# Third transformer with 16-row heads and q expanded over two tiles; scan in rounds of twelve sequences, y copied one step later

### What does this kernel compute?

```python
# stage 2, forward and backward in time: D_INNER = 512, D_STATE = 64
def step(hst, ins):
    dt_t, B_t, C_t, x_t = ins
    dA = jnp.exp(dt_t[:, :, None] * A)
    hst = hst * dA + (dt_t * x_t)[:, :, None] * B_t[:, None, :]
    y_t = jnp.einsum('bds,bs->bd', hst, C_t)
    return (hst, y_t)

# stage 4: D = 256, H = 16, HD = 16, MLP = 1024
def attention(h, Wqkv, bqkv, Wproj, bproj):
    qkv = (h @ Wqkv + bqkv).reshape(B, L, 3, H, HD)
    q, k, v = jnp.moveaxis(qkv, 2, 0)
    attn = jax.nn.softmax(jnp.einsum('blhd,bmhd->bhlm', q, k) * HD ** (-0.5), axis=-1)
    out = jnp.einsum('bhlm,bmhd->blhd', attn, v).reshape(B, L, D)
    return out @ Wproj + bproj
...
h = layernorm(x, g1, be1) * (1.0 + scale_msa) + shift_msa
x = x + gate_msa * attention(h, Wqkv, bqkv, Wproj, bproj)
h = layernorm(x, g2, be2) * (1.0 + scale_mlp) + shift_mlp
x = x + gate_mlp * (jax.nn.gelu(h @ W1 + b1, approximate=False) @ W2 + b2)
```

### What was edited?

The scan's loop has 5 iterations of twelve sequences in place of 20 of three. ScalarE's first copy of y stands before step 7 of the tile and not before step 6. In layer 3 a head has 16 rows: q and k fill two tiles each, q is written four times over with four different row masks, v's tile is laid out with 64 columns a head, and the attention output has two tiles, so that the projection has half as many terms. The host's arrays stay padded: the weights are loaded padded into `hid`, and three engines copy the used columns to `wqkv`; the projection's weights and the biases are loaded in eight pieces each.

```diff
@@ scan
+    ROUND = 4 * HB
...
-            with eng.Fori(0, (SEQS - 1) // HB - 1) as g:
-                for q in range(HB):
-                    body(HB * g + (1 + q), False, False, (1 + q) % HB)
+            with eng.Fori(0, (SEQS - 1 - HB) // ROUND) as g:
+                for q in range(ROUND):
+                    body(ROUND * g + (1 + q), False, False, (1 + q) % HB)
...
-                            if j == BEHIND and not (first and e < 2):
+                            if j == BEHIND + 1 and not (first and e < 2):
                                 take_y(k - 2, e)
@@ transformer
-    HR, dh = (DH2, DH2) if layer == 2 else (PADH, DH3)
+    HR, dh = (DH2, DH2) if layer == 2 else (DH3, DH3)
...
+    LEAD = HR * (PT - 1)
...
-        vt = sb("v", [P, VT, VW]) if layer == 2 else sb("v", [P, VT, H, HR + HALF])
+        vt = sb("v", [P, VT, VW]) if layer == 2 else sb("v", [P, VT, LEAD + H * HALF])
...
+                def unpadded():
+                    sp.dma_start(hid[:, 0:6, :].rearrange("p (c n) m -> p c (n m)", c=FC),
+                                 io["Wqkv3"].rearrange("(c p) m -> p c m", p=P)).then_inc(s["wqkv_in"], 16)
+                    for a in range(2):
+                        for j in range(4):
+                            to = slice(HALF * a + HR * j, HALF * a + HR * (j + 1))
+                            of, at = slice(PADH * j, PADH * j + HR), VEC["bq3"][0] + a
+                            sp.dma_start(bias[to, 0:11], io["vecs"][of, at:at + 11]).then_inc(s["bias_in"], 16)
+                    for a in range(2):
+                        for j in range(4):
+                            to = slice(HALF * a + HR * j, HALF * a + HR * (j + 1))
+                            sp.dma_start(wo[to], io["Wo3"].rearrange("(t a j w) m -> a j w t m", a=2, j=4, w=PADH)[a, j, 0:HR]
+                                         ).then_inc(s["wo_in"], 16)
...
+            def columns_of(n):
+                return (wqkv[:, :, VW * n:VW * (n + 1)].rearrange("p c (h d) -> p c h d", d=HR),
+                        hid[:, 0:6, :].rearrange("p (c n) (h w) -> p c n h w", c=FC, w=PADH)[:, :, n, :, 0:HR])
@@ gpsimd (the same on scalar with columns_of(1) after deviation1(0),
@@         and on vector with columns_of(0) between centre1(0, 0) and scale1(0))
+                if layer == 3:
+                    pool.wait_ge(s["wqkv_in"], 16)
+                    pool.tensor_copy(*columns_of(2)).then_inc(s["wv"], 1)
@@ tensor
-                                vt[:, 2 * b + kb, head, HR * (1 - v):HR * (1 - v) + HALF]
+                                vt[:, 2 * b + kb, HALF * head + LEAD - HR * v:HALF * (head + 1) + LEAD - HR * v]
...
                 pe.wait_ge(s["wqkv_in"], 16)
+                if layer == 3:
+                    for n in "qkv":
+                        pe.wait_ge(s["w" + n], 1)
@@ vector
                             for v in range(PT):
-                                op = dve.tensor_scalar(qf[:, m, v, :], bank, vec[:, at:at + 1],
+                                op = dve.tensor_scalar(qf[:, m, v, :], bank, bias[:, 2 * m:2 * m + 1],
                                                        rows_of[:, v:v + 1], ALU.add, ALU.mult)
```

More of the change, by code:

```diff
@@ L1661, in transformer @@
         rows_of = sb("rows", [P, PT])
+        bias = sb("bias", [P, 12])
         mb = [keep["mb"], sb("mb1", [P, PAIR, NMOD])]
@@ L1675, in transformer @@
         norm1 = Jobs([("mean1", "v", 1), ("var1", "a", 1)], 2, base=4)
-        s = {n: sem(n) for n in ("wqkv_in wo_in w1_in w2_in ones ident zero rows x_in vec_b vec_n "
+        s = {n: sem(n) for n in ("wqkv_in bias_in wq wk wv wo_in w1_in w2_in ones ident zero rows x_in vec_b vec_n "
                                  "qkv_mm qkv_v qkv_a job_mm job_v job_a ln_mm ln_v ln_a "
@@ L1710, in _ @@
                 load(0, 0)
-                weights(wqkv, f"Wqkv{layer}")
-                weights(wo, f"Wo{layer}")
+                if layer == 2:
+                    weights(wqkv, "Wqkv2")
+                    weights(wo, "Wo2")
+                else:
+                    unpadded()
                 weights(w1, f"W1{layer}")
@@ L1755, in project @@
                                 else:
-                                    out = ps[:, qkv.bank(name), 0:H * dh]
-                                    w = wqkv[:, k, 2 * VW:3 * VW].rearrange("p (h w) -> p h w", w=HR)[:, :, 0:dh]
+                                    out, w = ps[:, qkv.bank(name), 0:VW], wqkv[:, k, 2 * VW:3 * VW]
                                 mm = pe.matmul(out, h1[:, k, t * P:(t + 1) * P], w, start=(k == 0), stop=(k == FC - 1))
@@ L1860, in slot @@
                     if first(i):
-                        pe.wait_ge(s["wo_in"], 16)
+                        pe.wait_ge(s["wo_in"], 16 if layer == 2 else 128)
                     wait(pe, s["o_done"], TILES * (i + 1))
@@ L1930, in take_v @@
                             else:
-                                to, of = vt[:, t, :, HR:HR + dh], bank[:, 0:H * dh].rearrange("p (h w) -> p h w", w=dh)
+                                to, of = (a.rearrange("p (h w) -> p h w", h=H)[:, :, 0:HR] for a in (vt[:, t, LEAD:], bank[:, 0:VW]))
                             act.copy(to, of).then_inc(s["qkv_a"], 1)
@@ L1935, in _ @@
                 deviation1(0)
+                if layer == 3:
+                    act.wait_ge(s["wqkv_in"], 16)
+                    act.copy(*columns_of(1)).then_inc(s["wk"], 1)
                 take_v(0)
@@ L1979, in take_qk @@
                         elif name[0] == "q":
-                            at = VEC["bq3"][0] + m
                             for v in range(PT):
-                                op = dve.tensor_scalar(qf[:, m, v, :], bank, vec[:, at:at + 1],
+                                op = dve.tensor_scalar(qf[:, m, v, :], bank, bias[:, 2 * m:2 * m + 1],
                                                        rows_of[:, v:v + 1], ALU.add, ALU.mult)
@@ L1986, in take_qk @@
                         else:
-                            at = VEC["bk3"][0] + m
-                            op = dve.tensor_scalar(kf[:, m, :], bank, vec[:, at:at + 1], None, ALU.add)
+                            op = dve.tensor_scalar(kf[:, m, :], bank, bias[:, 4 + 2 * m:5 + 2 * m], None, ALU.add)
                         op.then_inc(s["qkv_v"], 1)
@@ L2060, in _ @@
                 centre1(0, 0)
+                if layer == 3:
+                    dve.wait_ge(s["wqkv_in"], 16)
+                    dve.tensor_copy(*columns_of(0)).then_inc(s["wq"], 1)
                 scale1(0)
                 vectors(1)
+                if layer == 3:
+                    dve.wait_ge(s["bias_in"], 128)
                 take_qk(0, slice(0, 2 * MT))
@@ L2097, in slot @@
                             if layer == 3:
-                                at = VEC["bv3"][0] + tile
-                                op = dve.tensor_scalar(to, of, vec[:, at:at + 1], None, ALU.add)
+                                op = dve.tensor_scalar(to, of, bias[:, 8 + 2 * tile:9 + 2 * tile], None, ALU.add)
                             else:
```

### What did one profiled run look like?

How to read it: one execution, slowest core, us unless ns; L and a number is a source line. 1 busy time by engine, 2 the same in 40 slices (tenths; PEclk the granted TensorE clock), 3 DMA queues, 4 the chain that set the end, 5 groups by cost and what they waited for, 6 DMA issues and landing times. The chain is left out here.

```text
span 8305.2 us, 233928 instructions
## 1 busy us (share of the span) xinstructions
PE 7213.0 (87%) x94400; PEld 3879.0 (47%) x94400; DVE 6337.9 (76%) x5597; ACT 5946.5 (72%) x8090; POOL 1364.6 (16%) x799
## 2 busy tenths in 40 slices
PE   7999588888888888888888888887989999989998
PEld 5444344444444444444444444444444444445554
DVE  2555599999999999999999999997444544546554
ACT  2555599999999999999999999995233544445554
POOL 0000132222222222222232322231000000000000
PEclk9999798999988888999999988898999999999999
DMA  4666422222222222222222222223510000000000
GB/s 151 154 148 143 112 68 65 66 65 63 65 66 66 63 66 67 66 66 63 67 66 66 66 62 65 65 69 131 182 44 8 9 8 8 3 31 11 9 11 6
DMA packets 621179, 542.24 MB, mean 65 GB/s; under 512 B 490224, under 2 KB 528752, under 8 KB 606448
## 3 DMA queue, kind: packets, MB, share of 16 engines
q1 hardware_dynamic: 620032, 526.35, 21.8%
HBM read 380.72 MB, written 145.49 MB: 63 GB/s over the span
## 5 line engine op out<-in xcount | busy, mean ns | idle before, releaser
L1266 DVE TENSOR_TENSOR_SCAN s_h<-s_decay,s_h 128x1040 f32<-128x1040 f32 x2048 | 4618.2, 2323 | 166.8 <-ACT s_decay L1190 162.8
L1161 ACT COPY s_h<-s_pb 128x1024 f32<-128x1024 f32 x2048 | 2516.3, 1229 | 232.0 <-PE s_pb L1092 205.1
L1105 PE MATMUL s_py<-s_h,s_cz 128*32 128x128 f32 x32768 | 2516.7, 437 | 1.9 <-DVE s_h L1266 1.9
L1190 ACT ACTIVATE s_decay<-s_pa 128x1024 f32<-128x1024 f32 x2048 | 2177.2, 1063 | 56.8 <-issue 44.4
L1077 PE MATMUL s_pa<-s_dl,s_al 18*128 18x64 bf16 x32768 | 912.7, 198 | 705.4 <-ACT s_decay L1190 564.2
L1105 PEld LDWEIGHTS s_py<-s_h,s_cz 128*32 128x32 f32 x32768 | 1057.3, 126 | 460.5 <-issue 4.7
L1077 PEld LDWEIGHTS s_pa<-s_dl,s_al 18*128 18x128 bf16 x32768 | 662.8, 98 | 1029.5 <-ACT s_decay L1190 907.7
L1092 PEld LDWEIGHTS s_pb<-s_ul,s_bl 18*128 18x128 bf16 x16384 | 494.5, 97 | 1071.3 <-ACT s_h L1161 859.1
L1092 PE MATMUL s_pb<-s_ul,s_bl 18*128 18x128 bf16 x16384 | 870.9, 229 | 70.4 <-issue 54.4
L1233 POOL TENSOR_TENSOR s_h<-s_h,s_one 128x64 f32<-128x64 f32 x384 | 715.2, 1863 | 723.5 <-DVE s_h L1266 723.5
L1221 POOL TENSOR_TENSOR s_cz<-s_cl,s_one 128x128 f32<-128x128 f32 x256 | 318.8, 1245 | 2762.1 <-PE s_py L1105 2750.4
(11 more groups left out here) (218 smaller groups left out, 5977.0 us busy)
## 6 DMA issues: line engine op xcount, KB each, us to landing
s_bl<-B SPq DMA_DIRECT2D x1024, 72.0 KB
s_ul<-U SPq DMA_DIRECT2D x1024, 72.0 KB
s_dl<-D SPq DMA_DIRECT2D x1024, 72.0 KB
s_al<-A SPq DMA_DIRECT2D x256, 144.0 KB
D<-p_dp SPq DMA_DIRECT2D x64, 384.0 KB, 6.5
U<-p_up SPq DMA_DIRECT2D x64, 384.0 KB, 5.6
B<-p_bz SPq DMA_DIRECT2D x144, 128.0 KB, 2.2
SZ<-p_sz SPq DMA_DIRECT2D x16, 1024.0 KB, 5.1
```

Source lines behind the costliest of these rows:

```text
L1105: mm = pe.matmul(py[e % 2][QR * q:QR * q + QR, 0:P], cz[e % 2][:, l * P + QR * q:l * P + QR * q + QR], states, start=(l == 0), stop=(l == ...
L1161: act.copy(out, pb[:].rearrange("p b t d -> p d b t")).then_inc(bu_done, 1)
L1190: act.activation(decay[(STEPS * e + 2 * z + j) % RING][:, :, 1:W], pa[j % 2][:], ACT.Exp).then_inc(exp_done, 1)
L1266: dve.tensor_tensor_scan(seg, decay[(STEPS * e + 2 * z + j) % RING][:].rearrange("p d w -> p (d w)"), seg, 0.0, ALU.mult, ALU.add).then_in ...
```

### How long did it take before?

| what | value |
|---|---|
| median of three runs | 8310.11 us |
| the profiled execution, its span | 8306.97 us, 8305.2 us |
| busy over the span: TensorE, VectorE, ScalarE, GpSimd | 87%, 76%, 72%, 16% |
| scan, window 1150 to 5950 us (4800 us): TensorE, VectorE, ScalarE busy | 4075, 4543, 4241 us |
| end of layer 2 and layer 3, window 7200 to 8305 us: the same | 997, 612, 575 us |
| granted TensorE clock in these two windows | 0.90, 0.97 |
| ScalarE waiting for TensorE before the first y copy, 1200 to 4200 us | 83.5 us in 161 waits |
| ScalarE waiting for "issue" before the exponential, same window | 36.0 us in 12 waits |
| fetched by the two instruction queues | 12.99 and 2.90 MB, for 233928 instructions |

### What was predicted before the run?

VectorE was taken to pace the scan, with 166.8 us idle to win. Turns 70, short waits 35 and layer 3 13 sum to 118 us: 8310 - 118 = 8192, put at 8195 us, range 8155 to 8245.

### Did it help?

The edit saved 1.6% of the run time.

| | before | after |
|---|---|---|
| median | 8307.85 us (8304.43 to 8311.34, 4 runs) | 8170.95 us (8168.74 to 8177.42, 4 runs) |
| the profiled execution's span | 8305.2 us | 8168.5 us |
| granted TensorE clock over the span | 0.923 | 0.948 |
| VectorE idle before the scan instruction | 166.8 us | 33.7 us |

The ratio is 0.9836, with a 95% interval of 0.9819 to 0.9854: 136.9 us less. The predicted 8195 us was 24 us too high, inside its range.

The account below looks back on a forecast made before the run.

Parts of the forecast that it names:

- What bounds the scan: Scan: VectorE sets the pace, busy 4618.2 us; its 166.8 us idle, nearly all waiting for ScalarE's exponential, is the most available.
- The split into turns and short waits: Scan: VectorE's idle time divides into about 70 us at 15 removed loop turns and some 70 us of short waits.
- 15 turns of the loop: Scan loop: the long body takes away 15 of 20 turns, each costing VectorE 4.8 us, about 70 us.
- the moved copy: Scan tiles: copying y one step later saves ScalarE about 0.4 us a tile; 35 us of the short waits counted.
- A body fed worse: Scan loop: one further 3.16 us stall per sequence would cost 190 us, giving about 8380 us; chance of slower 0.04.
- Layer 3: Layer 3: halved projection, fewer k products, and savings in the first products and last unit give 13 us in all.
- The residual's end: Layer 3: stays at the projection's old end, as VectorE's nine writes take 6.6 us, not 4.39 for six.
- The first set of q, k and v products: Layer 3's start: the first set of q and k products gains 7 us, partly given back by three copies.
- from the residual to the MLP's first product: Layer 3, beside the norm's chain: about 0.9 us comes out per unit, 7 us in all.
- the k products removed behind the residual: Layer 3: k products of 3.60 us, x8, lie mostly beside the norm's chain; about 0.9 us per unit gained.
- the last unit alone: Layer 3's last unit, which has no q to write, gains 3.5 us.
- The copies at the start: Layer 3's start: three copies behind the load of the weights give back part of the 7 us gain; no size given.

### Why was the prediction right in its total and wrong in its parts?

**The main cause.** The kernel gained 136.9 us (8307.85 to 8170.95), of which 126.9 us lie in the scan, and one line did that: ScalarE's copy of y, one step later in the tile. With that line alone, loop and layer 3 as before, the kernel took 8176.75 us, 128.1 us less than the kernel before beside it (8304.83 us). Before, ScalarE waited 0.52 us in each tile for TensorE's last output product, and its tile took 18.13 us where VectorE's takes 18.06: the two ran in step, and every stall of ScalarE reached VectorE. With the copy moved, ScalarE's tile takes 17.28 us; it runs ahead until the ring of six decay tiles is full. Its lead over VectorE at the last step before a turn of the loop was 0.2 to 0.9 us before (3.8 us at the first) and is 10.0 to 10.2 us now, more than a turn takes, and VectorE scans 2048 times without a wait after the first.

**What bounds the scan.** It was predicted that VectorE sets the pace, that its idle time of 166.8 us is all that there is to win, and that ScalarE is as loaded. That held: idle time is all that went, and the scan's busy time hardly moved (4618.2 to 4624.4 us). But 33.7 of the 166.8 us are the one wait at the start, which is still there; 133.1 us could be won, and all of them were.

**The split into turns and short waits: the step that failed.** It was predicted that 15 turns of the loop at 4.8 us give 70 us, and that the moved copy gives 35 of some 70 us of short waits. The loss at a turn was taken as fixed, to be removed only with the turn. It is not: the stall on ScalarE stays (3.56 us, "issue", in one turn of the run with the moved copy alone) and is hidden by the lead. So the copy alone was worth 128.1 us and not 35, and the twelve-sequence rounds, worth 89.8 us alone (8215.04 us), add nearly nothing to it: the copy alone gives 128.1 us and the whole scan with both gained 126.9 us.

**Where luck helped the total.** The idle time before the change was 33.7 us at the start, 102.9 us at the 19 turns with the short waits right behind them, and 30.2 us elsewhere. The prediction's 70 us of short waits counted the start among them, and some of the waits behind the turns; half of that amount, 35 us, came out near the 30.2 us that were there, all of which went. The 15 turns were put too low, at 70 us: the run with the rounds alone shows 82.7 us for them. And the 20.2 us at the four turns that are left were not counted at all, though the lead took them away. Taken in this order, rounds first, the terms come out in the right size: on top of the rounds the moved copy is worth 44.1 us with layer 3 (8215.04 to 8170.95), an estimated 37 to 41 without it. In the other order the rounds are worth nothing. The sum of 105 us against 126.9 us is right in size, but not because each part has a gain of its own.

**The test of the lead.** With three spare copies put in front of the moved y copy, the kernel took 8269.41 us: ScalarE's tile took 17.9 to 18.2 us, nearly VectorE's 18.06, its lead before a turn was 0.0 to 2.0 us from the second turn on, and each turn cost VectorE 4.2 us again, while no waits were left between the turns. So the order of the operations alone does not bring the gain; ScalarE's spare time does. With the same spare copies and rounds of twelve it took 8183.46 us, mostly as there are 15 turns fewer to lose at: the lead before the last three turns was 2.3 to 3.8 us, and VectorE still lost 1.3 to 3.5 us at each of them. The length of the round matters where ScalarE has little time to spare.

**The turn as a stall.** The Trainium skill, page "Runtime: NRT & Kernel Launch", section "Instruction fetch mechanics", says that a taken branch whose target is not in the window of pages at hand forces a fetch before execution goes on. The trace agrees with a stall at each turn, of 2.3 to 3.5 us on ScalarE before the change and 3.1 to 3.6 us after; that it is a fetch is not shown by any run here. The same section gives this as a reason to unroll; here a body four times as long was worth 89.8 us without a lead and about nothing with one.

**A body fed worse (the way to a slower time).** A further stall in every sequence of the long body was named as the risk. It didn't come: with the rounds alone the kernel was 89.8 us faster, and the trace has the stall only at the four turns.

**Layer 3.** 13 us were predicted, and the traces before and after give 6.7 us; layer 3 changed alone gave 6.9 us by the times (8297.91 us, ratio 0.999, 0.998 to 1.0) and 2.8 us in its one trace. Three steps of it held. The residual's end stayed where it was: from the last attention output to it are 10.6 to 10.7 us before and 10.3 to 10.6 us after, since VectorE's nine writes take the place of the halved projection. The first set of q, k and v products fell from 19.2 to 12.5 us, about 7 us as predicted. And from the residual to the MLP's first product, where 0.9 us a unit was to come out, 14.0 us became 12.0 to 13.7 us.

What failed is what came next. The prediction put the k products removed behind the residual at 8 instructions and 3.60 us; 16 fell away there (156 to 140), an estimated 7.2 us at the same 0.45 us each. TensorE then idled 3.7 to 5.1 us before the MLP in each of the first six units, where it had not idled before. The MLP's first 16 instructions took 8.8 to 10.0 us for 7.1, at a granted clock of 0.88 to 0.97 over the part for 1.00, and from the residual to the store of the output 51.1 to 54.1 us passed for 51.4 to 51.7. The run with layer 3 alone shows the same (51.1 to 54.7 us), and none of the five traces with the old layer 3 does: there the idle time is 0.0 us and the 16 instructions take 7.1 us in every unit. From the first unit's residual on, over five whole units, 588.8 us became 591.5 us, where 4.5 us less were expected. The rest, to the end of the kernel, went from 277.9 to 275.8 us, 2.1 us less where the last unit alone was to give 3.5. The copies at the start, which were to give some back, cost nothing: from the load of x to the first q product are 18.4 us before and 18.3 us after.

### What carries over to other kernels?

Where two engines run in step with nearly equal loads, a short wait of one in each round is worth more than its own sum, as it also takes away the lead that would hide rare stalls; so compare the period of each engine over a round, and not the waits alone. A ring of buffers hides a stall only if its producer is quicker than its consumer: spare time per round, times the rounds between two stalls, must exceed the stall, and the ring must be deep enough to hold that lead (here six tiles, some 10 us, against 5 us a turn). And two changes that remove the same idle time from different ends don't add.

### What did the runs show of the hardware?

- Each turn of the hardware loop stalled ScalarE 2.3 to 3.6 us and TensorE 2.6 to 3.3 us in the kernels before and after ("issue" on TensorE in the timeline), with the short body and with the long one. The two instruction queues fetched 15.9 MB before and 15.1 MB after for some 233 thousand instructions, 68 and 65 bytes for each that ran, though the long body is four times the short one. That the body is fetched again in every iteration is how this reads; no run tests it.
- A few us after one such stall (at 2555 us in the run with the moved copy alone) TensorE's eight bf16 instructions took 0.60 us, where they had taken 0.40 us, and were back at 0.40 us some 11 us after it. The granted clock was 1.00 in the 12 us before the stall and 0.50 from 3 to 7 us after it: the turn also cost clock for some steps.
- With fewer products in layer 3 the MLP's first products were slower: 8.82 us for 7.13 after 3.74 us of idle time in one unit, 9.87 us after 5.10 us in another, with MLP windows at a granted clock of 0.88 to 0.97 for 1.00, so for a part of the time at 1.2 and not 2.4 GHz. The Trainium skill, page "TensorE: Matmul & The Clock Gate", Part 1, says that the array's clock depends on how busy it has lately been; the trace agrees. That the removed products are what had kept the clock up was not tried.
